# Where a scan kernel issues its row scatters and eight of its gathers, and products over 64 and 48 rows in pairs

**Profile.** The page is one execution under the profiler, slowest core; times in us unless marked ns, Lnnn a source line. Parts: engine busy times, 40 slices in busy tenths (PEclk is TensorE's granted clock), DMA queues, the critical chain, the costliest instruction groups (busy, mean ns, idle before and its releaser), DMA issues. The chain is left out here.

```text
span 1158.1 us, 14155 instructions
## 1 busy us (share of the span) xinstructions
PE 1041.4 (90%) x4364; PEld 613.1 (53%) x4364; DVE 831.3 (72%) x997; ACT 686.1 (59%) x1408; POOL 745.0 (64%) x351
## 2 busy tenths in 40 slices
PE   8978899999889889888988986768999999999995
PEld 3333353444435435334443532423788898999895
DVE  7879999999999999999999999999341111111111
ACT  2767669758758767875864873554544444444441
POOL 5876676679769858868976976796334433333333
PEclk9989999999999999999999997888999999999998
DMA  2323632722633453372273345366279887888772
GB/s 56 88 96 90 176 89 93 199 91 90 181 104 112 124 148 116 94 200 83 97 182 102 124 119 153 103 175 173 58 180 205 195 211 186 192 197 209 191 175 23
DMA packets 103755, 158.60 MB, mean 137 GB/s; under 512 B 11922, under 2 KB 83042, under 8 KB 103680
## 3 DMA queue, kind: packets, MB, share of 16 engines
q1 hardware_dynamic: 85680, 127.62, 37.5%
q0 software_dynamic: 18000, 30.08, 14.0%
HBM read 126.06 MB, written 18.21 MB: 125 GB/s over the span
## 5 line engine op out<-in xcount | busy, mean ns | idle before, releaser
L684 POOL TENSOR_TENSOR hc<-hst,c_bc 128x1536 f32<-128x1536 f32 x126 | 433.2, 3438 | 158.7 <-DVE dbu L1692 155.9
L1273 PE MATMUL y_ps<-hc,ident 128*128 128x512 f32 x756 | 386.9, 653 | 87.3 <-POOL hc L684 87.1
L978 ACT ACTIVATE decay_ps<-delta,a_neg 128x512 f32<-128x512 f32 (+1 forms) x384 | 246.4, 679 | 217.1 <-DVE hst L1676 175.4
L1273 PEld LDWEIGHTS y_ps<-hc,ident 128*128 128x128 f32 x756 | 147.2, 205 | 290.0 <-issue 165.1
L1676 DVE TENSOR_TENSOR_SCAN hst<-decay_ps,dbu 128x1024 f32<-128x1024 f32 x115 | 263.4, 2290 | 19.6 <-issue 5.8
L1692 DVE TENSOR_TENSOR dbu<-du,b_bc 128x1536 f32<-128x1536 f32 (+1 forms) x128 | 252.2, 1970 | 1.6 <-DVE du L1545 1.2
L716 POOL DMA_INDIRECT out<-ys,token x72 | 111.9, 1554 | 193.2 <-DMA out<-ys,token 88.6
L1105 ACT ACTIVATE xp<-tr,affine 64x256 f32<-64x256 f32 (+3 forms) x160 | 77.5, 536 | 136.2 <-PE tr L1378 135.6
L1400 PE MATMUL hp<-xp,w_sb 64*128 64x256 f32 (+1 forms) x1440 | 152.6, 363 | 0.0
L1667 DVE TENSOR_TENSOR_SCAN hst<-decay_ps,dbu 128x512 f32<-128x512 f32 x118 | 141.3, 1198 | 0.2 <-DVE dbu L1692 0.2
L1400 PEld LDWEIGHTS hp<-xp,w_sb 64*128 64x128 f32 x1440 | 126.4, 188 | 19.9 <-issue 8.1
(11 more groups left out here) (240 smaller groups left out, 1062.8 us busy)
## 6 DMA issues: line engine op xcount, KB each, us to landing
b_bc<-b_scratch SPq DMA_DIRECT2D x64, 512.0 KB, 4.4
c_bc<-c_scratch SPq DMA_DIRECT2D x64, 512.0 KB, 5.4
w_sb<-w SPq DMA_DIRECT2D x40, 576.0 KB, 5.7
w_sb<-w SPq DMA_DIRECT2D x40, 288.0 KB, 4.1
w_sb<-w SPq DMA_DIRECT2D x40, 192.0 KB, 4.0
xt<-lists SPq DMA_DIRECT2D x32, 197.0 KB, 4.6
delta<-du POOLq DMA_DIRECT2D x7, 768.0 KB, 6.8
delta<-sp_one POOLq DMA_DIRECT2D x7, 768.0 KB, 6.0
```

What stands on the lines that cost most here:

```text
L684: nc.gpsimd.tensor_tensor(hc[:, n % HS, :, :], hst[:, n % 2, :, :], c_bc[:, (n // CG) % 2, n % CG:n % CG + 1, :].broadcast_to([P, MT, CH]) ...
L978: nc.scalar.activation(decay_ps[:, m, t:CH], delta[:, s, m, t:CH], ACT.Exp, scale=a_neg[:, m, n:n + 1]).then_inc(decay_ready, 1)
L1273: mm = nc.tensor.matmul(y_ps[:, m, :], ident[:, :], hc[:, n % HS, m, :], start=False, stop=(n == N - 1))
```

**Starting point.**

| what | before |
|---|---|
| profiled execution: its own time / its span | 1159.84 / 1158.1 us |
| granted TensorE clock, mean | 0.96 |
| PE, DVE, ACT, POOL busy in the span | 1041.4, 831.3, 686.1, 745.0 us |
| the same in 310 to 420 us (110 us of scans) | 100.3, 107.6, 80.9, 87.4 us |
| the same in 860 to 1158 us (experts) | 285.3, 45.7, 120.0, 113.5 us |
| DVE L1692 dbu, min/median/max of 128 | 1728/1748/3100 ns |
| POOL L684 hc, mean of 126 | 3438 ns |
| POOL L659 scatter, min/median/max of 64 | 972/2332/2612 ns |
| POOL L652 gather, min/median/max of 32 | 997/1009/2355 ns |
| the last eight gathers (POOL) | 48.21 to 62.17 us |
| DVE waiting for ACT's decays, 110 to 820 us | 1.7 us, once |

**Reference program.**

```python
h = W[x]                                              # gather, (4, 1024, 192)
xin, res = split(layernorm(norm(h)) @ in_proj_w.T)    # 384 + 384
xin = silu(causal_conv4(xin) + conv_b)
dt, B, C = split(xin @ x_proj_w.T, [48, 64])          # 48 + 16 + 16
delta = softplus(dt @ dt_proj_w.T + dt_proj_b)
h_t = exp(delta*A) * h_t-1 + delta*B*u                # 384 channels x 16 states
y = (sum_n h_t*C + u*D) * silu(res)
h = h + y @ out_proj_w.T
x2 = layernorm(norm(h)); gates = top2(softmax(x2 @ router_w))
out = h + norm(h) + sum_e gates_e * (silu(x2 @ w1_e) @ w2_e)
```

**Change tried.** The scatters of chunk c-2, so far one after each of the states 0 to 7, are issued after the states 0 (two), 5, 11 (two), 12 and 14 (two); in the last chunk after 0 (two), 2 (three), 11, 12 and 13. Of the 32 gathers, the last eight move from ahead of the scans into chunk 1, at the places of SCATTERS. w_in_b, w_dt_sb, xn_b and dt_sb are held twice, once in each half of the partitions; the products IN0 and IN1 (their 64-row parts) and DT0 and DT1 (48 rows) are issued one behind the other on the two halves. ScalarE writes the second copies; two more weight loads are waited for at the start.

```diff
--- before.py
+++ after.py
@@ -92,7 +92,9 @@
 CARRIED_FROM = 3
 
 
-SCATTERS = {n: n for n in range(2 * TPC)}
+SCATTERS = {0: (0, 1), 5: (2,), 11: (3, 4), 12: (5,), 14: (6, 7)}
+LAST_SCATTERS = {0: (0, 1), 2: (2, 3, 4), 11: (5,), 12: (6,), 13: (7,)}
+GATHERED_LATE = 2 * TPC
 
 
 def pre_use(c, what):
@@ -189,7 +191,7 @@
         h_zero = sem("h_zero")
         half_ready = sem("half_ready")
         pad_zero = sem("pad_zero")
-        gathered = [sem(f"gathered{k}") for k in range(4)]
+        gathered = [sem(f"gathered{k}") for k in range(5)]
 
 
         ln_w, ln_b = (vec[:, 0:1], vec[0:DH, 1:2]), (vec[:, 2:3], vec[0:DH, 3:4])
@@ -287,16 +289,16 @@
 
         with ExitStack() as mctx:
             w_in_a = sb("w_in_a", [P, 2 * DI], F32, mctx)
-            w_in_b = sb("w_in_b", [DH, 2 * DI], F32, mctx)
+            w_in_b = sb("w_in_b", [P, 2 * DI], F32, mctx)
             w_x_sb = sb("w_x_sb", [P, MT, XR], F32, mctx)
-            w_dt_sb = sb("w_dt_sb", [R, DI], F32, mctx)
+            w_dt_sb = sb("w_dt_sb", [DH + R, DI], F32, mctx)
             conv_diag = sb("conv_diag", [P, MT, TAPS, P], F32, mctx)
             d_diag = sb("d_diag", [P, MT, P], F32, mctx)
             xn_a = sb("xn_a", [P, CH], F32, mctx)
-            xn_b = sb("xn_b", [DH, CH], F32, mctx)
+            xn_b = sb("xn_b", [P, CH], F32, mctx)
             xin = sb("xin", [P, MT, HALO + CH], F32, mctx)
             u_sb = sb("u_sb", [P, 2, MT, CH], F32, mctx)
-            dt_sb = sb("dt_sb", [R, CH], F32, mctx)
+            dt_sb = sb("dt_sb", [DH + R, CH], F32, mctx)
             bc_rows = sb("bc_rows", [32 + N, CH], F32, mctx)
             b_rows, c_rows = bc_rows[0:N, :], bc_rows[32:32 + N, :]
             sp_ln = sb("sp_ln", [P, MT, CH], F32, mctx)
@@ -456,9 +458,10 @@
         def _(sp):
             sp.dma_start(ids_sb[:, :], ids).then_inc(ids_in, 16)
             for dst, src in ((vec[:, :], c128), (ident[:, :], ident_d),
-                             (w_in_a[:, :], w_in[0:P, :]), (w_in_b[:, :], w_in[P:D, :]),
+                             (w_in_a[:, :], w_in[0:P, :]), (w_in_b[lower, :], w_in[P:D, :]),
+                             (w_in_b[upper, :], w_in[P:D, :]), (w_dt_sb[DH:DH + R, :], w_dt),
                              (w_x_sb[:, :, :], w_x.rearrange("(m p) r -> p m r", p=P)),
-                             (w_dt_sb[:, :], w_dt), (before[:, :], before_d),
+                             (w_dt_sb[0:R, :], w_dt), (before[:, :], before_d),
                              (router_a[:, :], router_w[0:P, :]), (router_b[:, :], router_w[P:D, :]),
                              (w_out_sb[:, :, :], w_out.rearrange("(m p) r -> p m r", p=P))):
                 sp.dma_start(dst, src).then_inc(weights_in, 16)
@@ -638,8 +641,14 @@
                 nc.gpsimd.tensor_tensor(carry[:, :, :], decay0[:, :, :], dbu0[:, :, :], ALU.add)\
                     .then_inc(carry_ready, 1)
 
+            def gather(g, landed):
+
+                nc.gpsimd.indirect_dma_start(
+                    h_all[:, g, :], None, emb, bass.IndirectOffsetOnAxis(ids_sb[:, g:g + 1].bitcast(U32), 0),
+                    bounds_check=VOCAB - 1, oob_is_err=False).then_inc(landed, 16)
+
             pool.wait_ge(ids_in, 16)
-            for g in range(GT):
+            for g in range(GT - GATHERED_LATE):
                 if g in (0, TPC):
                     pool.wait_ge(h_zero, 1 if g == 0 else 2)
                 if g == 2 * TPC - 1:
@@ -649,9 +658,7 @@
                     layer_norm_power(pool, pre_norm, 1)
                 if g == 3 * TPC + 5:
                     layer_norm_power(pool, pre_norm, 2)
-                nc.gpsimd.indirect_dma_start(
-                    h_all[:, g, :], None, emb, bass.IndirectOffsetOnAxis(ids_sb[:, g:g + 1].bitcast(U32), 0),
-                    bounds_check=VOCAB - 1, oob_is_err=False).then_inc(gathered[min(g // TPC, 3)], 16)
+                gather(g, gathered[min(g // TPC, 3)])
 
             def scatter(c, k):
 
@@ -685,8 +692,11 @@
                                             c_bc[:, (n // CG) % 2, n % CG:n % CG + 1, :].broadcast_to([P, MT, CH]),
                                             ALU.mult).then_inc(hc_ready, 1)
                     if c > 1:
-                        if n in SCATTERS:
-                            scatter(c - 2, SCATTERS[n])
+                        for k in (LAST_SCATTERS if c == NCH - 1 else SCATTERS).get(n, ()):
+                            scatter(c - 2, k)
+                    if c == 1:
+                        for k in SCATTERS.get(n, ()):
+                            gather(GT - GATHERED_LATE + k, gathered[4])
                     if c + 1 < NCH:
                         if n in (9, 11, 12):
                             add_term(c + 1, (9, 11, 12).index(n))
@@ -721,7 +731,7 @@
 
         @block.scalar
         def _(act):
-            act.wait_ge(weights_in, 16 * 10)
+            act.wait_ge(weights_in, 16 * 12)
             nc.scalar.preload_act_table_set(EXP_LN)
             nc.scalar.activation(a_exp[:, :, :], a_log, ACT.Exp).then_inc(a_exp_done, 1)
             act.wait_ge(a_exp_done, 1)
@@ -791,7 +801,11 @@
                 nc.scalar.activation(row[:, s, :, ROW_W], col[:, 2, :], ACT.Exp, scale=-1.0).then_inc(prob_exp, 1)
 
             def norm_out(c, part):
-                dst, rows = ((xn_a, P), (xn_b, DH))[part]
+                dst, rows = ((xn_a, P), (xn_b[lower, :], DH))[part]
+                if part == 1 and c > 1:
+                    k, uses = pre_use(c, "TB")
+                    act.wait_ge(filled[k], uses + 1)
+                    nc.scalar.activation(xn_b[upper, :], work[k][0:DH, :], ACT.Identity, scale=ln_w[1], bias=ln_b[1])
                 evacuate(c, ("TA", "TB")[part], dst[:, :], 0, rows, scale=ln_w[part], bias=ln_b[part])
 
             def xin_out(c, m):
@@ -819,7 +833,10 @@
             def rows_out(c):
                 k, uses = pre_use(c, "XP")
                 act.wait_ge(filled[k], uses + 1)
-                nc.scalar.activation(dt_sb[:, :], work[k][DT0:DT0 + R, :], ACT.Copy).then_inc(dt_ready, 1)
+                for half in (0, DH):
+                    if half == 0 or c > 0:
+                        last = nc.scalar.activation(dt_sb[half:half + R, :], work[k][DT0:DT0 + R, :], ACT.Copy)
+                last.then_inc(dt_ready, 1)
                 if c > 0:
 
                     act.wait_ge(c_stored, 32 * c)
@@ -896,7 +913,9 @@
             def row_sums(c):
 
                 if c == 3:
-                    act.wait_ge(gathered[3], 16 * (GT - 3 * TPC))
+                    act.wait_ge(gathered[3], 16 * (GT - GATHERED_LATE - 3 * TPC))
+                if c == NCH - 2:
+                    act.wait_ge(gathered[4], 16 * GATHERED_LATE)
                 k, uses = pre_use(c - 1, "TB")
                 act.wait_ge(filled[k], uses + 1)
                 settle(act, passed)
@@ -1149,7 +1168,7 @@
 
             pe.wait_ge(ones_ready, 1)
             spin(13, ones[:, :])
-            pe.wait_ge(weights_in, 16 * 10)
+            pe.wait_ge(weights_in, 16 * 12)
 
             def claim(use):
 
@@ -1183,8 +1202,20 @@
                 k = claim(pre_use(c, u))
                 x_a, x_b = (xm_a, xm_b) if c == 1 else (xn_a, xn_b)
                 nc.tensor.matmul(work[k][:, :], w_in_a[:, m * P:(m + 1) * P], x_a[:, :], start=True, stop=False)
-                nc.tensor.matmul(work[k][:, :], w_in_b[:, m * P:(m + 1) * P], x_b[:, :], start=False, stop=True)\
+                nc.tensor.matmul(work[k][:, :], w_in_b[lower, m * P:(m + 1) * P], x_b[lower, :], start=False, stop=True)\
                     .then_inc(filled[k], 1)
+
+            def project_pair(c):
+
+                moved(c, "TA")
+                moved(c, "TB")
+                banks = [claim(pre_use(c, u)) for u in ("IN0", "IN1")]
+                for m, k in enumerate(banks):
+                    nc.tensor.matmul(work[k][:, :], w_in_a[:, m * P:(m + 1) * P], xn_a[:, :], start=True, stop=False)
+                for m, k in enumerate(banks):
+                    side = (lower, upper)[m]
+                    nc.tensor.matmul(work[k][:, :], w_in_b[side, m * P:(m + 1) * P], xn_b[side, :],
+                                     start=False, stop=True).then_inc(filled[k], 1)
 
             def convolve(c, m):
 
@@ -1204,11 +1235,13 @@
                                           start=(m == 0), stop=(m == MT - 1))
                 mm.then_inc(filled[k], 1)
 
-            def project_dt(c, m):
+            def project_dt(c, *blocks):
                 pe.wait_ge(dt_ready, c + 1)
-                k = claim(pre_use(c, f"DT{m}"))
-                nc.tensor.matmul(work[k][:, :], w_dt_sb[:, m * P:(m + 1) * P], dt_sb[:, :],
-                                 start=True, stop=True).then_inc(filled[k], 1)
+                banks = [claim(pre_use(c, f"DT{m}")) for m in blocks]
+                for half, (m, k) in enumerate(zip(blocks, banks)):
+                    rows = slice(half * DH, half * DH + R)
```

(16 more changed lines are left out.)

**Outcome.** The kernel now needs 1.5% more time.

The changed kernel took 1176.76 us, the median of 4 runs (1169.21 to 1186.42); the kernel before 1160.65 us (4 runs, 1158.94 to 1163.45). The ratio is 1.0146, interval 1.0077 to 1.0214: slower by 1.5%. The profiled execution is the fastest of the four: 1169.21 us, span 1167.4 us, 9.3 us over the span of before. The traces can tell of these 9.3 us. Of the two runs at 1182 and 1186 us there is no trace; on record is their mean granted TensorE clock, 0.944 and 0.936, against 0.953 and 0.948 in the two faster ones.

The account below looks back on a forecast made before the run. VectorE was taken to set the time until the scans end. Chunks 2 to 6 +6, chunk 1 +5, chunk 7 about -3.5, start -1: about +6 us, 1166 us, range 1150 to 1175; slower 0.60.

Parts of the forecast that it names:

- the stretches of VectorE's products: Scans: a VectorE product beside a scatter lengthens; removing six such stretches and one of the small shift saves some 5.8 us per chunk.
- bound 3.8 us per chunk: Chunks with scatters: most that can be won, since a 1.66 us ScalarE wait hidden by stretches returns; 23 us in six.
- Side work: Scans: too short for scatters beside it; 0.7 us after state 0, 0.7 after 5, GpSimd about 1.7 late after 11.
- After state 12 one scatter and an issue stand beside 0.5 us, 1.4 us: Scans, after state 12: a scatter and a DMA issue beside 0.5 us of side work cost 1.4 us.
- The price of the places as a whole: Scans: the new scatter places cost 5.0 us per chunk against 3.8 saved, +1.2 in each of chunks 2 to 6.
- Chunks 2 to 6, forecast +6: Chunks 2 to 6: each +1.2 us from the new scatter places, +6 us together.
- Chunk 1, +5: Chunk 1, which had no scatters: pays the same for its gathers, +5 us.
- Chunk 7, -3.5: Chunk 7: better scatter places and no issues, about -3.5 us.
- The start, forecast -1: Before the scans: GpSimd is freed of 14 us of gathers, but its first product needs c_bc, landed at 61.1: -1 us.
- The pairs off the path: TensorE: pairs save about 1.2 us per chunk, off the path; two more ScalarE copies fit in its gaps.
- The way to the other side: Scatters beside short side work take nearly 1.0 us, new stretches 2 us per chunk, kernel 1148 us; faster given 0.30.

**Why the prediction missed the size.**

The kernel became slower, as forecast, but by more: +5.4 us and a range up to 1175 us were forecast, +16.1 us and 1176.76 us measured. The profiled executions differ by 9.3 us, and by parts the sum hides three misses. That the direction came right was luck: the loss came through a wait that the forecast did not have, and with that wait taken away the changed kernel was faster than the kernel before.

The main cause. The second of three accumulating DMAs that build delta stood behind the scatters (in chunk 1 the gathers) put after state 11. In chunk 3 it was issued 3.9 us after GpSimd's product of state 11 and not right behind it, now beside SyncE's loads of b_bc and c_bc (512 KB each, the rows of B and C for coming states), and landed in 9.5 us instead of 6.0. GpSimd waits for that landing before it issues the third, for 2.7 to 4.9 us in each of the chunks 1 to 6, and its product of state 13 stands behind that wait; VectorE then waited 3.5 us in chunks 1, 3, 5 and 6, and in chunks 2 and 4 its product took 4.4 and 5.8 us instead of 1.7. With the terms issued ahead of the scatters of the same step, and nothing else altered, the kernel took 1153.9 us, 0.5% faster than the kernel before (0.2 to 0.8%), and chunks 1 to 6 were 20 us shorter in its profile than in the changed kernel's; with the term alone made 3 us late in the kernel before, by idle fills on GpSimd and with no scatter moved, it took 1190.5 us, where the fills themselves are a part of the loss.

Point by point:

- Less is won than the stretches of VectorE's products suggest, since VectorE's wait of 1.66 us for ScalarE returns (bound 3.8 us per chunk): right. The wait is back in each of chunks 2 to 6.
- Side work, the small VectorE work beside which the scatters were put, is too short: right for the places after states 0 and 5 (0.7 and 0.7 us forecast; 0.6 and 0.6 measured in chunk 3) and for state 11 (1.7 us late forecast; two small products of VectorE took 2.09 us instead of 0.27). In chunk 3 it counts for some 3 us.
- "After state 12 one scatter and an issue stand beside 0.5 us, 1.4 us": this is the step that failed. It took the issue for 0.9 us of GpSimd's time. Ahead of the issue stands a wait for the landing of the DMA before it, whose issue had been put 4 us later behind the scatters after state 11, and whose landing grew by 3.5 us. The place cost 3.5 us of VectorE in chunk 3. The wait could have been read before: it stands in add_term, and in the kernel before the third DMA was issued 0.6 us after the second had landed.
- The price of the places as a whole, 5.0 us per chunk against the 3.8 saved, +1.2: with the terms issued first and the scatters where the change put them, chunks 2 to 6 came to -1.8, -1.1, -1.2, -1.1 and -1.8 us. Without the wait the places cost less than was forecast.
- Chunks 2 to 6, forecast +6: measured +9.8 (-0.3, +2.4, +2.5, +2.4, +2.8). Chunk 1, +5: measured +6.8. Chunk 7, -3.5: measured -1.8; why is not shown.
- The start, forecast -1: measured -5.4. The DMA of c_bc that landed at 61.1 us was taken for the one that GpSimd's first product needs. It was the load of the next two states. After the change the first product started at 55.31 us, 0.4 us before SyncE issued that load, and VectorE's wait of 5.83 us for it in the kernel before was gone. The name of a tile does not say which of its buffers a DMA fills; the order of issues does.
- The pairs off the path: TensorE is busy for 8.1 us less and nothing is won by it, as forecast. That ScalarE's two more copies fit in its gaps was not quite so: in chunks 1 to 6 VectorE now waits 0.3 to 0.7 us for decays two steps after the silus, in chunk 1 with the pairs alone too. The pairs alone took 1163.4 us, ratio 1.002, 0.9994 to 1.0046.
- The way to the other side, scatters that take nearly their undisturbed 1.0 us: they came to a mean of 1.30 us from 1.89, and that did not decide the time.

The error at the start cancels more than half of the others: the forecast parts sum to +6.5 us (given as about +6, and the time as +5.4), the measured ones to +9.4. The other 7 us of the median are not explained by a trace. They come from the two of the four runs that took 1182 and 1186 us, with lower mean clocks (0.944 and 0.936) than the two at 1169 and 1171 us (0.953 and 0.948); the changed kernel with one more idle matmul at the start, its scans the same, took 1169.55 us in the median of six.

On the exclusion of VectorE's and GpSimd's products, on which the forecast stretches rest: the Trainium skill, "SBUF — State Buffer", section "Who interferes with whom", says that a VectorE instruction with two SBUF inputs contends with a GpSimd instruction that reads SBUF, and calls the contention for the shared ports an exclusive lock. The traces agree: in the kernel before a product of 128 x 1533 took 2.59 us instead of 1.74, and after the change two products of 128 x 32 took 2.09 us instead of 0.27 while GpSimd's product ran; scans, which read the decays from PSUM, and the gating of y kept their durations.

**What to carry to other kernels.**

An engine that issues DMAs in order is a queue: before putting work ahead of an issue, look for who waits for that DMA's landing, and put the chained DMA first and the free ones behind. A landing time belongs to its moment: moved by 2 or 3 us it may meet other loads and grow by half or more. When a wait is hidden by a stretch elsewhere, chunks that lack the stretch show it; and read from the issues, not from names, which buffer's load a product needs.

**What the runs showed of the hardware.**

- An accumulating DMA of 768 KB landed in 6.0 to 6.7 us when issued 3.2 to 3.5 us ahead of two loads of 512 KB, in 6.8 us when 1.8 us ahead, in 7.9 us when 0.9 us ahead, in 9.5 to 11.4 us when 0.5 us ahead to 0.1 behind (the kernel before with the late term), and in 9.3 to 10.1 us when 0.7 or 0.8 us behind.
- In the scans a scatter or a gather took GpSimd 1.0 to 1.1 us when VectorE ran no product with two SBUF inputs, and 2.2 to 2.6 us when it began near the start of such a product, which kept its 1.75 us. It took what the product still had to run and some 0.9 us more: 2.61 with 1.70 us left, 2.34 with 1.46, 1.82 with 0.90, 1.49 with 0.61 (the last two with the terms issued first). So two scatters in a row beside 1.7 us of gating cost one free and one stretched.
- Ahead of the scans TensorE kept 2.4 GHz over an idle gap of 0.6 to 1.4 us in five profiled kernels and fell to 1.2 GHz for some 15 us after 1.97 and 2.23 us in two others; there chunk 0 ended 8 us later than in the changed kernel (the pairs and the late gathers, scatters as before), and 3.4 us later than in the kernel before (the pairs alone). The gap had grown from both ends: the idle matmuls ended 0.9 and 1.0 us earlier than in the kernel before, why is not known, and the statistics of the first gathers began 0.8 and 1.0 us later, beside two more weight loads.
